# Attention over 32 passes: the banks of the products with V copied out, one reciprocal and one product for both heads, other steps for ScalarE's side jobs

### Which function is being tuned?

```python
rel_idx = jnp.clip(pos[None, :] - pos[:, None], -32, 32) + 32
scores = einsum('bihd,bjhd->bhij', Q, K) / 8 + einsum('bihd,ijd->bhij', Q, rel_k_emb[rel_idx]) / 8
attn = softmax(scores)
ctx = einsum('bhij,bjhd->bihd', attn, V) + einsum('bhij,ijd->bihd', attn, rel_v_emb[rel_idx])
x = layernorm(x + ctx.reshape(B, S, D) @ Wo.T)
# then a feed-forward part with 8-bit activations and ternary weights, a convolution, silu, and a second layernorm
```

### What was edited?

- The banks psc and psm are emptied at step 3: VectorE copies the context rows into a new tile avs, 64 rows from each bank, while ScalarE takes Ln of the sums; the banks' next products wait for these two and no longer for the normalised result. The reciprocal (exp of minus Ln) is one instruction of 128 rows at step 4, and the product with it one of 128 rows at step 6.
- The first product with V of a pass comes at step 3, and one follows in each step; before it was two each at steps 5 and 6 and none at steps 3 and 4.
- ScalarE copies both pairs of rows of m, the one of VectorE being gone.
- The exp of the windows is four instructions of 384 columns at steps 0, 2, 6, 7 (before: two of 768 at 6 and 8); f's four pieces are at steps 9, 10, 12, 15 (before: 9 to 12); the sums of weights come one step later.

The semaphores' counts follow, and m_slots and m_dve are gone.

```diff
+F_STEPS = (9, 10, 12, 15)
+E_STEPS = (0, 2, 6, 7)
...
+        self.avs = at("avs", 512, F32)
...
     def av_items(self, g):
         n, i = g // 16, g % 16
-        out = []
-        if i == 5 and n < NP:
-            out = [16 * n, 16 * n + 1]
-        elif i == 6 and n < NP:
-            out = [16 * n + 2, 16 * n + 3]
-        elif i >= 7 and n < NP:
-            out = [g - 3]
-        elif i <= 2 and n:
-            out = [g - 3]
-        return out
+        if i >= 3:
+            return [g - 3] if n < NP else []
+        return [g - 3] if n else []
     def av_parts(self, b, u):
...
     def p2_free(self, e, k):
         if k >= 2:
             e.wait_ge(self.sem["p2_act"], k - 1)
-        if k - 2 in self.m_slots:
-            e.wait_ge(self.sem["m_dve"], self.m_slots[k - 2] + 1)
     def pe_p1(self, e, g):
@@ -613,7 +604,6 @@
         u = self.order(b)[i]
         self.p2_free(e, k)
         if i == 0 and hp == 0:
-            e.wait_ge(s["m_dve"], n + 1)
             e.wait_ge(s["p2_act"], self.k_m[n] + 1)
         o, near = self.p2(k), self.bands(b, u)
         kt, q = self.kbt(n, hp) + u * 128, self.qmt(n, hp)
@@ -635,7 +625,8 @@
             if i == 0 and hp == 0:
                 e.wait_ge(s["vb_in%d" % (n % 2)], 64 * (n // 2 + 1))
             if i == 0 and n:
-                e.wait_ge(s["nrm"], 2 * n - 1 + hp)
+                e.wait_ge(s["ln"], 2 * n - 1 + hp)
+                e.wait_ge(s["cx"], 2 * n - 1 + hp)
             e.wait_ge(s["p2_act"], self.k_s[a, hp] + 1)
             pt = (2 * a + hp) % NPT * 512
             for j, (t0, t1, slot) in enumerate(self.av_parts(b, u)):
@@ -686,7 +677,7 @@
                 if g + LEAD < NG:
                     self.pe_p1(e, g + LEAD)
                 if self.f_at(g):
-                    self.pe_f(e, g // 16 + 3, g % 16 - 9)
+                    self.pe_f(e, g // 16 + 3, F_STEPS.index(g % 16))
                 if self.m_at(g):
                     self.pe_m(e, g // 16 + 1)
                 if self.w_at(g):
@@ -715,8 +706,9 @@
     def act_m(self, e, m):
         s, k = self.sem, self.k_m[m]
         e.wait_ge(s["p2"], k + 1)
-        q = self.qmt(m, 1)
-        e.activation(self.qm[0:2, q:q + 512], self.p2(k)[0:2, :], AF.Copy).then_inc(s["p2_act"], 1)
+        q = self.qmt(m, 0)
+        e.activation(self.qm[64:66, q:q + 512], self.p2(k)[64:66, :], AF.Copy)
+        e.activation(self.qm[0:2, q + 512:q + 1024], self.p2(k)[0:2, :], AF.Copy).then_inc(s["p2_act"], 1)
     def act_exp(self, e, g, hp):
         s, k, x = self.sem, self.k_s[g, hp], 2 * g + hp
@@ -725,24 +717,30 @@
         e.wait_ge(s["p2"], k + 1)
         e.activation(self.pt[:, x % NPT * 512:x % NPT * 512 + 512], self.p2(k), AF.Exp).then_inc(s["p2_act"], 1)
-    def act_e(self, e, n, hp):
-
-        s = self.sem
-        if hp == 0 and n >= 2:
+    def act_e(self, e, n, q):
+
+        s = self.sem
+        if q == 0 and n >= 2:
             e.wait_ge(s["u_out"], 32 * (n - 1))
-        e.wait_ge(s["eb"], 2 * n + hp + 1)
-        o = (n % 2 * 2 + hp) * 4 * WIN
-        e.activation(self.pw[:, o:o + 4 * WIN], self.sraw[:, o:o + 4 * WIN], AF.Exp).then_inc(s["pw"], 1)
-
-    def act_norm(self, e, n, hp):
+        e.wait_ge(s["eb"], 2 * n + q // 2 + 1)
+        o = (n % 2 * 8 + 2 * q) * WIN
+        e.activation(self.pw[:, o:o + 2 * WIN], self.sraw[:, o:o + 2 * WIN], AF.Exp).then_inc(s["pw"], 1)
+
+    def act_ln(self, e, n, hp):
+
         s = self.sem
         c, d = slice(64 - 64 * hp, 128 - 64 * hp), slice(64 * hp, 64 * hp + 64)
         e.wait_ge(s["ctx"], 2 * n + hp + 1)
         if n:
-            e.wait_ge(s["nrm"], 2 * n - 1 + hp)
-        e.activation(self.lnt[c, :], self.av(hp)[c, :], AF.Ln).then_inc(s["ln"], 1)
-        e.wait_ge(s["ln"], 2 * n + hp + 1)
-        e.activation(self.rc[d, :], self.lnt[c, :], AF.Exp, scale=-1.0).then_inc(s["rc"], 1)
+            e.wait_ge(s["rc"], n)
+        e.activation(self.lnt[d, :], self.av(hp)[c, :], AF.Ln).then_inc(s["ln"], 1)
+
+    def act_rc(self, e, n):
+        s = self.sem
+        if n:
+            e.wait_ge(s["nrm"], n)
+        e.wait_ge(s["ln"], 2 * n + 2)
+        e.activation(self.rc[:, :], self.lnt[:, :], AF.Exp, scale=-1.0).then_inc(s["rc"], 1)
...
         self.act_m(e, 0)
         for g in range(NG):
             n, i = g // 16, g % 16
+            if i == 3 and n:
+                self.act_ln(e, n - 1, 0)
+                self.act_ln(e, n - 1, 1)
             self.act_exp(e, g, 0)
-            if i == 3 and n:
-                self.act_norm(e, n - 1, 0)
             self.act_exp(e, g, 1)
-            w = self.abs_tile(g - 3)
+            if i == 4 and n:
+                self.act_rc(e, n - 1)
+            w = self.abs_tile(g - 4)
             if w is not None and w % 2 == 0:
                 self.act_abs(e, w)
-            if i == 3 and n:
-                self.act_norm(e, n - 1, 1)
             if self.f_at(g):
-                self.act_f(e, n + 3, i - 9)
-            if i in (6, 8):
-                self.act_e(e, n, i // 2 - 3)
+                self.act_f(e, n + 3, F_STEPS.index(i))
+            if i in E_STEPS:
+                self.act_e(e, n, E_STEPS.index(i))
...
-    def dve_mrow(self, e, m):
-        s, k = self.sem, self.k_m[m]
-        e.wait_ge(s["p2"], k + 1)
-        q = self.qmt(m, 0)
-        e.tensor_copy(self.qm[64:66, q:q + 512], self.p2(k)[64:66, :]).then_inc(s["m_dve"], 1)
-
-    def dve_normalise(self, e, n, hp):
+    def dve_ctx(self, e, n, hp):
+
         s = self.sem
         d = slice(64 * hp, 64 * hp + 64)
-        e.wait_ge(s["rc"], 2 * n + hp + 1)
+        if n and hp == 0:
+            e.wait_ge(s["nrm"], n)
+        e.wait_ge(s["ctx"], 2 * n + hp + 1)
+        e.tensor_copy(self.avs[d, :], self.av(hp)[d, :]).then_inc(s["cx"], 1)
+
+    def dve_normalise(self, e, n):
+        s = self.sem
+        e.wait_ge(s["rc"], n + 1)
+        e.wait_ge(s["cx"], 2 * n + 2)
         q0 = (n % 8) * S + (n // 8) * 512
-        e.tensor_mul(self.qt[d, q0:q0 + 512], self.av(hp)[d, :], self.rc[d, :]).then_inc(s["nrm"], 1)
+        e.tensor_mul(self.qt[:, q0:q0 + 512], self.avs[:, :], self.rc[:, :]).then_inc(s["nrm"], 1)
...
-            if g == 17:
-                self.dve_mrow(e, 0)
...
         for g in range(NG):
             n, i = g // 16, g % 16
-            if i == 14 and n + 1 < NP:
-                self.dve_mrow(e, n + 1)
+            if i == 3 and n:
+                self.dve_ctx(e, n - 1, 0)
+                self.dve_ctx(e, n - 1, 1)
             if g + LEAD in (24 * 16, 25 * 16):
                 self.dve_edge(e, (g + LEAD) // 16, 3, 160)
             if g + LEAD < NG:
                 self.dve_max(e, g + LEAD)
                 if (g + LEAD) % 16 == 15:
                     self.dve_m(e, (g + LEAD) // 16)
-            if i == 4 and n:
-                self.dve_normalise(e, n - 1, 0)
-                self.dve_normalise(e, n - 1, 1)
-            w = self.abs_tile(g - 3)
+            if i == 6 and n:
+                self.dve_normalise(e, n - 1)
+            w = self.abs_tile(g - 4)
...
         for hp in range(2):
-            self.dve_normalise(e, NP - 1, hp)
+            self.dve_ctx(e, NP - 1, hp)
+        self.dve_normalise(e, NP - 1)
...
-        e.wait_ge(s["pw"], 2 * n + 2)
+        e.wait_ge(s["pw"], 4 * n + 4)
```

More of the change, by code:

```diff
@@ L197, in _counts @@
         self.k_f, self.k_m, self.k_s, self.k_w = {}, {}, {}, None
-        self.m_slots = {}
         for m in range(3):
@@ L203, in _counts @@
         self.k_m[0] = k
-        self.m_slots[k] = 0
         k += 1
@@ L211, in _counts @@
             if self.f_at(g):
-                self.k_f[n + 3, i - 9] = k
+                self.k_f[n + 3, F_STEPS.index(i)] = k
                 k += 1
@@ L215, in _counts @@
                 self.k_m[n + 1] = k
-                self.m_slots[k] = n + 1
                 k += 1
@@ L222, in f_at @@
     def f_at(self, g):
-        return g // 16 + 3 < NP and 9 <= g % 16 < 13
+        return g // 16 + 3 < NP and g % 16 in F_STEPS
     def m_at(self, g):
@@ L780, in act_attention @@
         for hp in range(2):
-            self.act_norm(e, NP - 1, hp)
+            self.act_ln(e, NP - 1, hp)
+        self.act_rc(e, NP - 1)
     def dve_max(self, e, g):
@@ L793, in dve_max @@
             if t == 0 and hp == 0 and m >= 2:
-                e.wait_ge(s["pw"], 2 * (m - 1))
+                e.wait_ge(s["pw"], 4 * (m - 1))
             o = ((m % 2 * 2 + hp) * 4 + t) * WIN - k0
@@ L801, in dve_edge @@
         if m >= 2:
-            e.wait_ge(self.sem["pw"], 2 * (m - 1))
+            e.wait_ge(self.sem["pw"], 4 * (m - 1))
         e.memset(bass.AP(self.sraw, (m % 2 * 8 + t) * WIN + w, [[16 * WIN, 128], [4 * WIN, 2], [1, 32]]), -1e30)
@@ L1106, in sp_oproj @@
                         in_=self.x_in[tt * 128:(tt + 1) * 128, :]).then_inc(s["xr_in%d" % tt], 16)
-        e.wait_ge(s["nrm"], 2 * NP)
+        e.wait_ge(s["nrm"], NP)
         e.dma_start(out=self.cw[:, :], in_=self.cw_in[:, :]).then_inc(s["cwb_in"], 16)
@@ L1568 @@
```

(2 more changed lines are left out.)

### What does the profiler show before the change?

How to read it: one execution, slowest core, us unless ns; L and a number is a source line. 1 busy time by engine, 2 the same in 40 slices (tenths; PEclk the granted TensorE clock), 3 DMA queues, 4 the chain that set the end, 5 groups by cost and what they waited for, 6 DMA issues and landing times.

```text
span 2167.3 us, 31357 instructions; the slowest of 8 cores (2143.8 to 2167.3 us)
## 1 busy us (share of the span) xinstructions
PE 1679.3 (77%) x8450; PEld 752.2 (35%) x8450; DVE 1478.6 (68%) x1968; ACT 1037.4 (48%) x1681; POOL 646.3 (30%) x551
## 2 busy tenths in 40 slices
PE   4999677777788888888888887653756888888876
PEld 1434333333333343443443433222222333333332
DVE  7238677767677777777777772886557677676693
ACT  0100367667677777777777765000542524425400
POOL 3001011111111266666666631221006032060070
PEclk9999899989998999999999998875978999999998
DMA  9947677867766588888878745544000010310323
GB/s 153 205 126 188 184 161 166 160 177 144 181 164 178 125 197 179 187 204 193 181 198 196 174 113 129 183 145 160 1 1 10 21 49 20 98 44 20 108 86 102
DMA packets 268110, 287.93 MB, mean 133 GB/s; under 512 B 168809, under 2 KB 213866, under 8 KB 267434
## 3 DMA queue, kind: packets, MB, share of 16 engines
q1 hardware_dynamic: 237866, 239.79, 43.2%
q0 software_dynamic: 30080, 46.15, 11.2%
HBM read 200.59 MB, written 76.09 MB: 128 GB/s over the span
## 4 chain that ended last, share of the span: by engine, by line
PE 47%; DVE 19%; issue 12%; ACT 9%; DMA 8%; SPq 2%; POOL 1%; DVEq 0%; ACTq 0%; POOLq 0%
PE pss L620 9%; PE pss L600 7%; PE pss L1247 5%; PE pss L1266 5%; PE psm L643 4%; PE psc L643 4%; DVE xq L1471 3%; DMA wst<-w_in 3%; PE pss L433 3%; DVE mxc L797 3%; ACT pt L726 2%; DMA u_d<-pw 2%; ACT h L1335 2%; ACT hab L1399 2%; SPq L1048 1%
## 5 line engine op out<-in xcount | busy, mean ns | idle before, releaser
L726 ACT ACTIVATE pt<-pss 128x512 bf16<-128x512 f32 x1024 | 565.1, 597 | 269.1 <-PE pss L620 154.2
L797 DVE TENSOR_REDUCE mxc<-pss 128x1 f32<-128x1024 f32 x512 | 619.3, 1218 | 87.0 <-PE pss L600 84.4
L620 PE MATMUL pss<-qm,kb 128*128 128x512 bf16 x1024 | 375.4, 392 | 172.7 <-ACT pt L726 90.9
L1247 PE MATMUL pss<-xqt,w1q 128*128 128x512 bf16 x1024 | 264.2, 417 | 106.9 <-DVE h L1383 106.9
L600 PE MATMUL pss<-kb,qm 128*128 128x512 bf16 x1024 | 329.3, 393 | 1.2 <-DVE mxc L797 1.0
L1433 POOL TENSOR_TENSOR h<-h,s2c 128x1024 f32<-128x1024 f32 x56 | 150.3, 2720 | 473.0 <-ACT s2c L1424 473.0
L1328 ACT ACTIVATE h<-pss,cb,cw 128x512 f32<-128x512 f32 x128 | 98.9, 779 | 288.6 <-PE pss L1247 274.2
L620 PEld LDWEIGHTS pss<-qm,kb 128*128 128x128 bf16 x1024 | 100.3, 99 | 382.9 <-issue 342.3
L1266 PE MATMUL pss<-w2s,xq 128*128 128x512 fp8e4 x768 | 216.6, 392 | 19.4 <-DVE xq L1471 9.1
L796 DVE COPY sraw<-pss 128x192 f32<-128x192 f32 (+1 forms) x288 | 95.2, 330 | 183.6 <-PE pss L605 101.3
L643 PE MATMUL psc<-pt,vb 128*128 128x512 bf16 (+3 forms) x696 | 208.3, 346 | 11.0 <-DMA vb<-v_d 8.5
(11 more groups left out here) (160 smaller groups left out, 2300.0 us busy)
## 6 DMA issues: line engine op xcount, KB each, us to landing
wst<-w_in SPq DMA_DIRECT2D x128, 512.0 KB, 6.0
kb<-k_d SPq DMA_DIRECT2D x64, 256.0 KB, 4.3
w2s<-w2q_d SPq DMA_DIRECT2D x64, 256.0 KB, 2.7
f_d<-fbuf POOLq DMA_DIRECT2D x64, 192.0 KB, 4.8
cbuf<-f_d POOLq DMA_DIRECT2D x64, 192.0 KB, 4.7
u_d<-pw SPq DMA_DIRECT2D x64, 192.0 KB, 5.1
xr<-x_in SPq DMA_DIRECT2D x16, 512.0 KB, 3.8
x_d<-xr SPq DMA_DIRECT2D x16, 512.0 KB, 2.6
```

The costliest lines, as they stand in the source:

```text
L620: x = e.matmul(o, self.kb[:, kt:kt + 128], self.qm[:, q:q + 512], start=True, stop=not near)
L726: e.activation(self.pt[:, x % NPT * 512:x % NPT * 512 + 512], self.p2(k), AF.Exp).then_inc(s["p2_act"], 1)
L797: e.reduce_max(self.mxc[:, c:c + 1], self.pss[g % 2][:, :], axis=AX).then_inc(s["mx"], 1)
L1247: m = e.matmul(self.f1bank(f), self.w1q[:, kc * DH + hc * 128: kc * DH + hc * 128 + 128], self.xqt[:, kc * S + b * 512: kc * S + b * 512 + ...
```

### What were the times without the change?

| what | before |
|---|---|
| time, median of 3 runs | 2168.81 us (2164.5 to 2172.82) |
| the profiled execution: its time, its span | 2168.95 us, 2167.3 us (core 3) |
| TensorE, VectorE, ScalarE, GpSimd busy, of the span | 77%, 68%, 48%, 30% |
| 600 to 1200 us: row maxima taken (16 to a pass) | 290, so 33.1 us a pass |
| same stretch: exp of a score tile; piece f; copy of two rows of m | 597 ns; 492 ns; 585 ns on ScalarE, 689 ns on VectorE |
| same stretch: Ln and exp of 64x512; exp of a window of 768 columns | 593 or 579 and 629 ns; 848 ns |
| same stretch: product of 64x512 with the reciprocal, VectorE | 671 or 694 ns |
| same stretch: two row-maxima matmuls back to back when undisturbed | 0.59 us |
| 400 to 600 us: TensorE, VectorE, ScalarE busy; granted clock; DMA share | 155.96, 143.17, 140.26 of 200 us; 0.93; 0.72 |
| 600 to 800 us | 166.49, 149.15, 145.06 of 200 us; 0.94; 0.66 |
| 1000 to 1200 us | 169.60, 148.38, 148.00 of 200 us; 0.97; 0.80 |

### Did it help?

New time over old: 0.9614, so faster.

The changed kernel takes 2085.73 us, the median of 4 runs (2073.04 to 2113.67); beside it the kernel before took 2166.65 us (2161.18 to 2172.82). The ratio is 0.9614, with a 95% interval of 0.9562 to 0.9665. The profiled execution has a span of 2088.4 us on its slowest core, core 7; the other cores lie between 2043.4 and 2065.7 us. All of the gain lies in the attention.

The account below looks back on a forecast made before the run. TensorE was taken to bound the attention, busy about 84% from 600 to 1200 us. 21 late passes at 2.5 us and 10 early at 3.5 make 87, less 1 at the end: predicted 2085 us, range 2045 to 2140.

Parts of the forecast that it names:

- 2.4 us of waits: Steps 3 to 5: TensorE waits 2.4 us a pass while ScalarE runs two pairs of Ln and exp between score exps.
- the copies out of the banks: Emptying the banks psc and psm was counted as a cost of some 0.3 us a pass.
- The slow spell: After the idling at steps 3 to 5 a matmul pair takes 1.01 us, 0.59 undisturbed; about 1.2 us a pass.
- Taking VectorE out of the copy of m: Step 14: TensorE's 1.5 us wait a pass falls to about 1.0, with two copies in a row on ScalarE.
- the price of f's last piece at step 15: It holds up GpSimd's addition that the first window exp, at step 0, waits for; about 0.9 us cost.
- The relief of the early passes: Chain from window exp to ScalarE's sum: exp ends a step earlier, sum comes one later; some 3.5 us, 1 counted.
- the other half of that argument: Early passes: the window exp ends a step earlier, part of some 3.5 us of relief together with the later sum.
- ScalarE's load: Net gain of nearly 3 us a pass taken as 2.5, as ScalarE has about 27 us of work in 30.

### Why the prediction came out right, and where its terms did not

The forecast was 2085 us, and 2085.73 were measured. The closeness is luck: the forecast's own sum (2168.81 less 86) gives 2083, the changed kernel's four executions lie 40 us apart, and one large term of the sum was wrong by a factor of three and was made up for by others.

The main cause of the outcome is the emptying of the banks psc and psm, together with the spreading of the first products with V over steps of their own. Before, ScalarE did two pairs of Ln and exp between the exps of step 3, and TensorE stalled 1.50 and 0.84 us on the slots of the scores. With this part alone put back into the changed kernel, both stalls return to the hundredth and the time goes from 0.9614 to 1.0055 of the kernel before: 96 us, all of the gain and more. How much is the banks and how much the products with V was not tried.

- This part was forecast to be worth 2.4 us of waits and 1.2 of slow matmuls a pass, less 0.3 for the copies out of the banks, 3.3 in all. The total was right: the late passes take 34.1 us with the part put back and 30.8 without, 3.3; the early ones differ by 2.4. The waits were right as well: TensorE waits 2.5 us a pass longer for the exps in the late passes with the part put back.
- The slow spell was given too much. With the part put back TensorE is busy 1.0 us a pass longer in the late passes (28.0 against 26.9), but matmuls at the lower clock are only about 0.4 of that, an estimate from two more matmuls a pass of 0.59 us instead of 0.38. Where the two stalls were followed by slow matmuls (the kernel before, 734.48 to 739.52 us), TensorE needed 5.04 us for the stretch behind the first stall; where the same stalls were not (the part put back, 708.10 to 712.89), it needed 4.79. So in the one pass compared the slow matmuls cost 0.25 us and not 1.2, as TensorE has to wait there all the same. Nor is the clock of the early passes due to this part: on core 0 in 250 to 600 us it went from 0.91 to 0.98 with the whole change, and is still 0.97 with the part put back. The two levels are 1.2 and 2.4 GHz, so 0.91 means that about 18% of the stretch was at the lower one. No part that was put back alone brings 0.91 back (0.95 to 1.00 on core 0).
- Taking VectorE out of the copy of m (the two rows of maxima) was forecast to save 0.5 us a pass (1.5 less 1.0). With the copy put back the kernel is 0.012 slower, 26 us or 0.84 us a pass. The direction was right; the stall left over is 0.78 us and not 1.0, and TensorE's busy time, 0.5 us a pass longer in the late passes with the copy put back, was not counted in; most of it is matmuls at the lower clock, 3.9 a pass over 0.48 us against 1.7.
- The step that failed is the price of f's last piece at step 15. (f is the relative key product; GpSimd stores its four pieces and reloads them as cbuf.) The mechanism was named: GpSimd's addition comes late, and the window exp at step 0 waits for it. It was sized at 0.9 us a pass. With f's pieces alone back at steps 9 to 12 the kernel is 0.0377 faster, 82 us or 2.6 us a pass, three times the term. Two things were missed. The slack that the first steps were thought to have is not there: ScalarE waits 2.4 us in every pass, and 1.80 of it reach TensorE. And f's store and reload come late as well, so that TensorE waits for cbuf, 17.4 us in 600, which was not in the sum at all. With GpSimd's addition moved ahead of the store and f left late, the first wait is gone and 1.5 of 2.7 us of a late pass are back; the second wait stays.
- The relief of the early passes was undersized: 3.5 us were thought possible and 1 was counted. With f early, putting the sums of weights back one step costs 0.020, 43 us, and 2.9 us in each of the first 11 passes. The window exps' new steps, the other half of that argument, bring nothing that shows.
- Some 0.4 us a pass was kept back for ScalarE's load. No run shows it as a cost: with f early and all of ScalarE's other work in place, TensorE's late wait for the exp is 1.3 us in 500.

Added up in shares of the time before: banks 0.0441, m 0.0120, sums 0.0200, window exps 0.0014, f minus 0.0377, together 0.0398, against a measured 0.0386. That they nearly add is a weak check: they were measured on different chips, each in the presence of the others, and by the intervals of the ratios the sum is uncertain by about 0.017, an estimate. The total came out right because f's term was too small by about 50 us while the terms of the sums (by about 30), of ScalarE's load (by 12) and of m (by 10) were too cautious.

A passing note on order: the Trainium skill, page "PSUM — Partial Sum Buffer", section "Engine vs sequencer instructions", says that the queues of ScalarE, VectorE and GpSimd are strictly first in, first out. The trace agrees: GpSimd sat idle for 8.19 us with the maxima for its additions ready since step 11, because the store waiting for f's last piece stood ahead of them.

### What carries over to other kernels?

When a small job is moved to a later step because its engine has room there, follow all who wait for it in program order: here one piece of 0.49 us, three steps later, cost 2.6 us a pass through GpSimd's queue and back through ScalarE's. A bank that the next accumulation needs can be emptied by a plain copy at once, with the long chain of the result run from the copy. A fallen clock need not cost what its slow matmuls add up to: measure the time between two points of the pass with and without it, as TensorE may have had to wait there anyway. A sum of terms that hits the total is not yet an explanation: putting single parts back showed that the changed kernel still held 82 us.

### What did the runs show of the hardware that was not expected?

- VectorE's cast of 8 columns (f32 to bf16, one input) took 1.49 us instead of 0.19 when it began 20 ns after a GpSimd addition of 1.48 us on SBUF, and the subtraction on 8 columns behind it 1.33 instead of 0.20 beside the second addition. It was so each time in 240 to 600 us of one core, 11 casts and 10 subtractions. It is as if VectorE stood still until the addition was done: the cast ended at 441.72 us, the first of the two additions at about 441.7. The Trainium skill, page "SBUF — State Buffer", section "SBUF: two separate sides", describes the ports that GpSimd and VectorE share as "an exclusive lock, not a bandwidth split", held for a whole instruction; of VectorE's instructions it names those in a 2-port mode and those with two inputs in SBUF. The subtraction has two, and its durations agree with that; the cast has one, its durations look the same, and no row shows the mode it ran in.
- The granted clock falls with the stalls, but not by them alone. On core 0 in 250 to 600 us it was 0.91 before, 0.98 after and 1.00 with f early; with f early and the sums of weights a step earlier it was 0.94. But with the banks put back, and both old stalls with them, it was 0.97. In the pass of the kernel before that was looked at most closely, the matmuls ran slow after two stalls of only 1.50 and 0.84 us with a few matmuls between; with the banks put back the same two stalls stood in a pass at 708 us and the matmuls behind them ran at full speed. In the last 20 passes there are slow matmuls in 11 to 13 passes of each core before, in none to 5 after, and in 11 to 15 with the banks put back. VectorE's copy of m put back alone, which only lengthens one stall of a pass from 0.78 to 1.6 us, brings as many slow matmuls in these passes (3.9 a pass) as the banks do (3.8).
- Transfers of the same bytes landed later in the changed kernel: cbuf's reload in 6.1 us (median; 4.7 before), the store to u_d in 8.2 (5.1), a weight load in 6.9 (6.0). The shorter passes are not the cause of all of it. With the window exps, f and the sums put back the late passes are shorter still (28.6 us), and the store to u_d lands in 5.7 us and the weight load in 5.8; only cbuf stays at 6.2. Which of the changed steps makes the store slow was not tried.
